# Weight loads cut into pieces of at most 512 words per partition

## The diff under test

Each load is issued as pieces of at most 512 words (2 KB) per partition, in the same order and on the same queue. All pieces of a load add to the load's one semaphore, and TensorE waits for the sum. Loads of 512 words stay one DMA; in all ten DMAs become 38.

```diff
+PIECE = 512
+
+
+def pieces(first, last):
+
+    at, end = W_OFF[first][0], sum(W_OFF[last])
+    return [(x, min(x + PIECE, end)) for x in range(at, end, PIECE)]
+
+
+def landed(load):
+
+    name, first, last = next(l for l in LOADS if l[0] == load)
+    return 16 * len(pieces(first, last))
+
+
@@ tensor_program
             def ready(w):
 
-                once(pe, sem(f"w_{load_of(w)}"), 16)
+                load = load_of(w)
+                once(pe, sem(f"w_{load}"), landed(load))
@@ SyncE's program
                 def fetch(name, first, last):
-                    at, end = W_OFF[first][0], sum(W_OFF[last])
-                    sp.dma_start(w_sb[:, at:end], w_d[:, at:end]).then_inc(sem(f"w_{name}"), 16)
+
+                    for at, end in pieces(first, last):
+                        sp.dma_start(w_sb[:, at:end], w_d[:, at:end]).then_inc(sem(f"w_{name}"), 16)
```

## The computation

```python
# block 0: self-attention (causal), attention to ctx, two-layer MLP; 16 heads of 16
x1 = layernorm(x + mha(x, x, Wq1, Wk1, Wv1, causal=True))
x2 = layernorm(x1 + mha(x1, ctx, Wq2, Wk2, Wv2, causal=False))
x = layernorm(x2 + relu(x2 @ fc1_w.T + fc1_b) @ fc2_w.T + fc2_b)
# block 1: grouped attention (16 query heads, 4 key heads of 64) with rotary positions, gated MLP
h = x + attention(rope(rms(x) @ Wq), rope(rms(ctx) @ Wk), rms(ctx) @ Wv) @ Wo
x = h + (silu(rms(h) @ Wgate) * (rms(h) @ Wup)) @ Wdown
# block 2: attention of layernorm(x) to layernorm(ctx), with biases
x = x + attention(q, k, v) @ Wo + bo
# block 3: attention to ctx, scores scaled by a mask and clipped
x = layernorm(x + attention(q, k, v) @ Wo + bo) * gamma + beta
```

## The kernel as it stood

| what | value |
|---|---|
| time, three runs | 531.58, 532.07 and 608.85 us, median 532.07 us |
| span of the profiled execution | 529.0 us; its cores 524.4 to 529.0 us |
| TensorE busy | 496.8 us (94%) |
| VectorE, ScalarE, GpSimd busy | 324.5, 302.1, 166.9 us |
| chain that ended last | TensorE 83%, VectorE 10%, ScalarE 3%, issue 2%, DMA 1% |
| TensorE's waits for weights, first 120 us | 6.3 us in 2 waits |
| DMA over the span | 17.20 MB read from device memory, 1.05 MB written |
| DMA rate, 10 to 30 us | 260 and 236 GB/s in the two stretches of 10 us |

### Profiler output for the unedited kernel

One profiled execution on the slowest core, in us unless ns is written; L12 is line 12 of the kernel. 1 busy time (PEld: TensorE's weight loads), 2 busy tenths in 40 slices (PEclk: granted clock), 3 DMA queues, 4 the chain that ended last, 5 costly groups with the idle time before them and its releaser, 6 DMA issues.

```text
span 529.0 us, 15271 instructions; the slowest of 8 cores (524.4 to 529.0 us)
## 1 busy us (share of the span) xinstructions
PE 496.8 (94%) x6280; PEld 418.1 (79%) x6280; DVE 324.5 (61%) x1066; ACT 302.1 (57%) x882; POOL 166.9 (32%) x330
## 2 busy tenths in 40 slices
PE   5969998999999999999999988999999999999974
PEld 4847787898698898887878867787988888888752
DVE  0756678898443134645987878884754452345586
ACT  2524554477974453478647554584775267637762
POOL 5222413679641100010024132773844223101001
PEclk9988999999999999999999999999999999999999
DMA  8733444000000000010000000000000000000000
GB/s 218 210 103 102 160 158 165 21 8 27 6 1 6 22 21 11 11 32 27 13 12 22 18 11 2 2 2 2 1 2 2 1 2 1 1 3 1 1 11 32
DMA packets 10310, 19.23 MB, mean 36 GB/s; under 512 B 1024, under 2 KB 8448, under 8 KB 9344
## 3 DMA queue, kind: packets, MB, share of 16 engines
q1 hardware_dynamic: 10240, 18.25, 10.9%
HBM read 17.20 MB, written 1.05 MB: 34 GB/s over the span
## 4 chain that ended last, share of the span: by engine, by line
PE 83%; DVE 10%; ACT 3%; issue 2%; DMA 1%; POOL 0%; SPq 0%; ACTq 0%; DVEq 0%; POOLq 0%
PE gen_ps L533 50%; PE gen_ps L525 9%; PE gen_ps L704 5%; PE scores_ps L650 5%; PE scores_ps L628 5%; PE scores_ps L624 3%; PE gen_ps L716 3%; DVE words L1161 2%; ACT probT L838 1%; PE scores_ps L686 1%; DMA w_sb<-weights_dram 1%; DVE probT L1157 1%; PE scores_ps L614 1%; DVE zn L1128 1%; PE scores_ps L667 1%
## 5 line engine op out<-in xcount | busy, mean ns | idle before, releaser
L533 PE MATMUL gen_ps<-actT,w_sb 128*128 128x128 f32 x1344 | 172.2, 280 | 8.4 <-DMA w_sb<-weights_dram 6.3
L533 PEld LDWEIGHTS gen_ps<-actT,w_sb 128*128 128x128 f32 x1344 | 161.3, 193 | 18.5 <-issue 8.0
L964 POOL TENSOR_TENSOR rstd<-ve,consts 128x1 f32<-128x1 f32 x56 | 32.4, 580 | 184.0 <-DVE ve L1121 141.8
L838 ACT ACTIVATE probT<-scores_ps 128x512 f32<-128x512 f32 x96 | 50.8, 603 | 44.4 <-PE scores_ps L686 44.4
L1161 DVE TENSOR_REDUCE words<-scores_ps 128x4 f32<-128x512 f32 x96 | 60.1, 683 | 11.3 <-PE scores_ps L628 11.0
L533 PE MATMUL gen_ps<-w_sb,actT 128*128 128x256 f32 x224 | 59.7, 391 | 1.1 <-ACT actT L901 1.1
L533 PE MATMUL gen_ps<-w_sb,wide 128*128 128x256 f32 x256 | 58.1, 380 | 0.0
L1046 POOL TENSOR_SCALAR prob<-prob,rden 128x128 f32<-128x128 f32 x128 | 45.9, 378 | 29.7 <-DVE rden L1220 29.5
L814 ACT ACTIVATE wide<-gen_ps 128x512 f32<-128x512 f32 x48 | 28.6, 598 | 45.5 <-PE gen_ps L704 34.7
L533 PEld LDWEIGHTS gen_ps<-w_sb,wide 128*128 128x128 f32 x256 | 47.6, 190 | 6.2 <-issue 0.2
L845 ACT ACTIVATE prob<-prob,negmax 128x128 f32<-128x128 f32 x128 | 49.5, 394 | 4.2 <-DVE negmax L1149 4.0
(11 more groups left out here) (122 smaller groups left out, 804.3 us busy)
## 6 DMA issues: line engine op xcount, KB each, us to landing
w_sb<-weights_dram SPq DMA_DIRECT2D x4, 1024.0 KB, 5.8
w_sb<-weights_dram SPq DMA_DIRECT2D x1, 2048.0 KB, 9.9
w_sb<-weights_dram SPq DMA_DIRECT2D x1, 1536.0 KB, 12.1
w_sb<-weights_dram SPq DMA_DIRECT2D x1, 1280.0 KB, 12.7
out_dram<-res SPq DMA_DIRECT2D x8, 128.0 KB, 1.8
w_sb<-weights_dram SPq DMA_DIRECT2D x3, 256.0 KB, 4.9
actT<-xT_dram SPq DMA_DIRECT2D x5, 128.0 KB, 2.1
rows_sb<-rows_dram SPq DMA_DIRECT2D x1, 640.0 KB, 7.9
```

The source lines that it names most:

```text
L533: last = nc.tensor.matmul(ps, lhsT(c), rhs(c), start=(c == 0), stop=(c == chunks - 1))
L838: ins = nc.scalar.activation(probT[:, slot, u, :, :], scores_ps[:, u, :], ACT.Exp)
L964: nc.gpsimd.tensor_tensor(dst, src, const("expo")[:, 0:width], ALU.pow)\
```

## A guess before measuring

The prediction took TensorE, busy 94% of the span, to bound the kernel. Added issues 0 us and surviving gap and slow-stretch savings -1.5 us took 532.07 to 530.5 us, range 526.5 to 535.5 us.

## On the chip

The kernel needs nearly the same time, 0.36% less.

With the weight loads cut the kernel took 530.46 us (median of seven executions, 529.42 to 530.67) against 532.05 us before (median of seven). The ratio is 0.9964 with a 95% interval of 0.9951 to 0.9977, so the change is a small gain of about 1.9 us (1.2 to 2.6).

What follows compares the result with a forecast made beforehand.

Steps and rivals of the forecast that it cites:

- The gap that was named: TensorE's 1.76 us wait before 33.23 us, for nothing the profile names; short rows would shorten it.
- long rows: Instruction delivery held up behind long rows of the 12 KB-per-partition load issued at 20.86 us, landing at 33.0 us.
- Gap and slow stretch are worth up to 3 us, half survives: TensorE's gap before 33.23 us plus slow matmuls after it: up to about 3 us, half surviving later waits, so -1.5 us.
- The slow stretch: After the gap before 33.23 us the clock fell; 32 matmuls of one line took 2.05 instead of 1.13 us.
- On the path that adds 0 us: 28 more DMA issues on SyncE and loads taking about as long (12.7 and 12.1 us to landing) add 0 us.
- SyncE's delay: 28 more issues at 0.43 us each: about 1.7 us behind the load at 5.73 us, 2.2 us behind 20.86 us.
- The way to the other side: Later issues delay a transfer or instruction fetch, or short rows move bytes slower: early stalls of 1 to 2 us, 536 us.

## Review

### Why the prediction was right in time and half right in cause

The main cause of the measured gain (532.05 to 530.46 us, ratio 0.9964): a block of TensorE's instructions is no longer held up behind one large DMA of weights, the 2 MB load of gate and up. The trace shows 50 packets of 16 KB on an instruction queue for TensorE's 12747 records (matmuls and weight loads), so a block is about 256 of them. The lag of a block is the time from the record 256 before the one that needs it, taken as the moment of asking, to the start of its packet. Before, 0.9 to 1.3 MB of weights went ahead of the block on seven cores, its lag was 2.8 to 5.4 us there, and TensorE stood 1.0 to 1.6 us near 63 us on the four with the longest lags, which were the four slowest. After, it was 0.2 to 0.4 MB on five cores, on the other three the block came before the load was issued, and no core stood near 63 us. With that one load cut and all others whole the ratio was 0.9966, as with all cut (0.9964); there no block came ahead of the load, and the lags were 1.2 to 2.8 us on all eight cores.

- The time, 530.5 us, was met by 530.46 us. The forecast kind of gain, a wait of TensorE that no engine or weight explains and that comes from instruction delivery behind large weight loads, is what the runs showed. Over all seven kernels and eight cores, at the two places, TensorE never stood over 0.17 us in the 72 cases with a lag up to 3.8 us, and always stood in the 40 with a lag of 4.0 us or more, 6.56 us at the longest lag of 9.4 us.
- The gap that was named was the wrong one. The prediction took the gap of 1.76 us before 33.23 us and said that short rows would shorten it. It became 1.22 us on that core, but it went from four cores to eight. The pieces of the load behind it are all issued by 24.7 us, before TensorE asks for the block at about 26 us, so the block finds the same load ahead of it. Its lag was 3.9 us before and 4.4 us after, in the median of the cores. The gain came from the second gap, which the prediction did not count, though the slowest core had it too (1.04 us).
- The reason given, long rows, failed. With rows left at up to 16 KB and 39 DMAs, the loads cut by partitions, the block asked for near 60 us came about as early as with short rows (a lag of 1.8 us against 1.6 us with only the largest load cut). What counts is how much was issued before the block is asked for: with the load of q2 and kv2 issued 6 us later, after the asking, the lag fell from 4.4 to 0.9 us and the stall near 33 us went from eight cores to none, and the same with nothing cut.
- "Gap and slow stretch are worth up to 3 us, half survives" gave 1.5 us by luck of the sum: both were still there. Taking away the gap near 33 us as well, by issuing the load of q2 and kv2 later, brought another 0.3% (ratio 0.9930), so that gap's worth was still in the kernel after the change.
- The slow stretch was not won back either. Near 36 us the granted clock fell to half, the lower level of 1.2 GHz, on four cores before (6.8 us long on the slowest, 3.4 us on three) and on seven after (6.8 us on one, 3.4 us on six), though on the slowest core the mean of 30 to 40 us rose from 0.80 to 0.87. Two of the four cores before had no gap near 33 us, and two cores with a gap kept the full clock. With the load moved and no gap on any core the clock still fell for 3.4 us on four, core 0 among them, where TensorE waits 2.26 us for the softmax just before. So the prediction's step from the gap to the slow clock is not borne out, and what part the gap has in it stays open.
- "On the path that adds 0 us" held for the weights: 6.3 us of waits became 6.8 us on the slowest core, and 6.3 to 6.5 us in the mean of the eight. The loads took about as long as forecast, 11.7 and 11.8 us from the first issue to the last landing instead of 12.7 and 12.1 us. SyncE's delay was mis-sized: the five pieces took 4.16 us to issue, 3.2 us more than the one load's 0.96 us (1.7 us was forecast), and the six took 2.9 us more (2.2 us forecast). TensorE's waits for weights show nothing of it.
- The way to the other side was real but small: in the one profiled execution of each kernel, the block asked for near 26 us was later by a few tenths with the load of q2 and kv2 cut (lags of 4.4 and 4.5 us, against 3.9 and 4.1 us with it whole), and the stall near 33 us was on 8 and 6 cores instead of 4 and 5.

The Trainium skill (DMA: Bandwidth & Descriptors, Queues, rings and completion order) says that each DMA engine takes turns between queues, a packet of descriptors at a time. By that rule, were a packet one DMA's share of 8 rows, 8 rows of 2 KB (84 ns each) would hold a block for 0.7 us as an estimate. The trace does not agree with packets of that size for the cut load of q2 and kv2: its block was 3.7 to 5.0 us late, against 0.8 to 1.0 us with the load issued after the asking. No run here shows how many rows an engine takes before it turns.

What stays open: why cutting the loads other than the largest saves something when that one is left whole (0.9980), and why the block got in sooner on the cores that were spared the stalls before (lags up to 3.7 us). Which engine a block belongs to is not in the trace; it is inferred from the counts of records, the places of the stalls and their going with the lag.

### What to carry to other kernels

Idle time that the profile gives to "issue", at the same place of the program on several cores and 256 records or a multiple apart, was late instruction blocks here; other idle time given to "issue" need not be, as the 0.80 us near 314 us on every core, which is at no such place. Compare all cores, since the slowest core alone does not show which stall sets the time. A large load in the queue can hold up an engine that does not need it yet. Issue it just after the busiest engine has asked for its next block, or in pieces if that moment falls into the load; pieces that are all issued ahead of that moment help nothing, and a cut by partitions can cost far more than it brings.

### What the runs showed of the hardware that was not expected

- The same weights in DMAs of 16 or 32 partitions moved at half the rate: 111 against 215 GB/s from 60 to 80 us on the slowest cores, with the DMA engines busy 0.86 and 0.82 of it. A packet of 16 KB took 2.0 us (median) in DMAs of 16 partitions and 0.61 us in the load over all 128, and the kernel was 2.5% slower. The Trainium skill (DMA: Bandwidth & Descriptors, Rules for kernel authors) advises one transfer over 128 partitions instead of two over halves, as they share the same engines; the trace agrees with the advice, and shows a loss of rate besides.
- TensorE went on 1.2 to 1.7 us after its block's packet had ended, in all 50 stalls behind the 700th, 1725th and 1980th records in the seven kernels (63.2 us on core 0 before, and 64.55 us), and the packet takes about 0.9 us. So a block has to start over 2 us before it is needed.
- The time in which SyncE issues one DMA is not fixed: the context load, which is not changed, took 0.59 to 1.73 us over the cores before and 0.68 to 2.01 us after, and the longest issue of a weight DMA was 0.92 to 1.77 us before and 1.52 to 1.96 us after, against 0.43 us as a rule.
